# Attention scores of a graph network as columns, spread by stride-zero transposes

**Profile.** The page is one execution under the profiler, slowest core; times in us unless marked ns, Lnnn a source line. Parts: engine busy times, 40 slices in busy tenths (PEclk is TensorE's granted clock), DMA queues, the critical chain, the costliest instruction groups (busy, mean ns, idle before and its releaser), DMA issues.

```text
span 943.9 us, 16917 instructions
## 1 busy us (share of the span) xinstructions
PE 865.6 (92%) x6144; PEld 800.2 (85%) x6144; DVE 740.3 (78%) x1923; ACT 585.9 (62%) x1237; POOL 367.3 (39%) x384
## 2 busy tenths in 40 slices
PE   3587999999999999999999999999999999999864
PEld 3487999999989999989998899989999998998753
DVE  8655979797887979787897979787897979788624
ACT  4344575766757585767767575766758576664523
POOL 6333334254443425244433425344342424433111
PEclk9788999999999999999999999999999999999877
DMA  7010011111110111111001111111011110000000
GB/s 250 23 45 23 1 46 46 46 45 45 41 36 15 47 45 46 46 45 46 24 24 45 45 47 45 45 45 46 1 46 46 45 46 23 2 23 1 11 13 22
DMA packets 27649, 37.38 MB, mean 40 GB/s; under 512 B 944, under 2 KB 18736, under 8 KB 27568
## 3 DMA queue, kind: packets, MB, share of 16 engines
q1 hardware_dynamic: 27568, 36.31, 11.8%
HBM read 27.92 MB, written 8.39 MB: 38 GB/s over the span
## 4 chain that ended last, share of the span: by engine, by line
PE 44%; DVE 39%; ACT 11%; issue 4%; DMA 1%; POOL 1%; SPq 0%; POOLq 0%; ACTq 0%; DVEq 0%
PE sums L1040 21%; DVE prob L768 16%; PE proj L1000 16%; DVE z L784 4%; ACT xl L442 3%; DVE hn L936 3%; PE rows L1013 3%; DVE xb L806 2%; DVE elu L795 2%; DVE halves L713 2%; PE turn L1059 2%; PE turn L1097 1%; DVE split L748 1%; DVE neg L734 1%; ACT relu_row L463 1%
## 5 line engine op out<-in xcount | busy, mean ns | idle before, releaser
L1040 PE MATMUL sums<-y,prob 128*128 128x129 f32 x2048 | 263.9, 282 | 10.4 <-DVE prob L768 5.2
L1040 PEld LDWEIGHTS sums<-y,prob 128*128 128x128 f32 x2048 | 251.3, 196 | 22.1 <-issue 8.8
L1040 PE MATMUL sums<-xl,prob 128*128 128x256 f32 (+1 forms) x1024 | 240.9, 386 | 6.9 <-DVE prob L813 5.0
L768 DVE SCALAR_TENSOR_TENSOR prob<-rows,r,mask 128x512 f32<-128x512 f32 x320 | 223.4, 740 | 0.7 <-PE rows L1027 0.7
L1040 PEld LDWEIGHTS sums<-xl,prob 128*128 128x128 f32 x1024 | 189.5, 192 | 37.7 <-issue 5.9
L1000 PE MATMUL proj<-w,hT 128*128 128x292 f32 (+2 forms) x1152 | 163.8, 299 | 6.2 <-POOL hT L384 6.2
L1000 PEld LDWEIGHTS proj<-w,hT 128*128 128x128 f32 x1152 | 154.4, 195 | 9.8 <-POOL hT L384 6.9
L384 POOL TENSOR_TENSOR hT<-whole,hT 128x512 fp32r<-128x512 f32 x64 | 80.8, 1289 | 170.6 <-ACT hT L457 170.6
L393 POOL TENSOR_TENSOR y<-xl,y 128x512 f32<-128x512 f32 x64 | 65.1, 1049 | 208.2 <-ACT y L494 208.2
L442 ACT COPY xl<-proj 128x258 f32<-128x258 f32 (+2 forms) x256 | 96.2, 376 | 45.0 <-PE proj L1000 42.3
L384 POOL TENSOR_TENSOR h2T<-whole,h2T 128x512 fp32r<-128x512 f32 x64 | 82.0, 1281 | 81.7 <-ACT h2T L457 81.7
(11 more groups left out here) (95 smaller groups left out, 1154.5 us busy)
## 6 DMA issues: line engine op xcount, KB each, us to landing
adj_in<-in_adj SPq DMA_DIRECT2D x16, 1024.0 KB, 5.0
x_in<-in_x SPq DMA_DIRECT2D x16, 512.0 KB, 3.9
out_x<-o SPq DMA_DIRECT2D x16, 512.0 KB, 2.9
prob<-in_L_gnn_W SPq DMA_DIRECT2D x2, 512.0 KB, 7.2
o<-in_L_gnn_att_src SPq DMA_DIRECT2D x1, 256.0 KB, 4.7
o<-in_L_gnn_att_dst SPq DMA_DIRECT2D x1, 256.0 KB, 6.5
prob<-in_L_gnn_W SPq DMA_DIRECT2D x1, 256.0 KB, 9.2
small<-in_L_gnn_a SPq DMA_DIRECT2D x2, 128.0 KB, 8.1
```

The source lines that it names most:

```text
L768: nc.vector.scalar_tensor_tensor(out=into[:, c, :], in0=rows_b[k][:], scalar=sc.r[:, c, i:i + 1], in1=mask[b.slot][:, c, :], op0=ALU.max, ...
L1040: last = nc.tensor.matmul(sums_b[k][:, j * n:(j + 1) * n], weight[:, c, d * P:(d + 1) * P], y(c), start=(c == 0), stop=(c == NC - 1))
```

**Starting point.**

| what | value |
| --- | --- |
| time, median of 3 (lowest to highest) | 944.61 us (940.65 to 945.82) |
| the profiled execution: time, span | 945.75 us, 943.9 us |
| mean granted PE clock | 0.969; 1.00 in every 50 us stretch read between 100 and 690 us |
| busy share: PE, DVE, ACT, POOL | 92%, 78%, 62%, 39% |
| stretch 490 to 540 us: PE, DVE, ACT busy | 49.22, 41.86, 33.36 of 50 us |
| chain that ended last, by engine | PE 44%, DVE 39%, ACT 11%, issue 4% |
| from one step to the next (same point of the chain, 488.77 and 542.47 us) | 53.70 us |

**Task.**

```python
def gat_layer(x, mask, W, a_src, a_dst, bias, concat):
    xl = (x @ W).reshape(B, N, H, F)
    asrc = jnp.einsum('bnhf,hf->bnh', xl, a_src)
    adst = jnp.einsum('bnhf,hf->bnh', xl, a_dst)
    e = jax.nn.leaky_relu(asrc[:, :, None, :] + adst[:, None, :, :], 0.2)
    e = jnp.where(mask[..., None], e, NEG_INF)
    attn = jax.nn.softmax(e, axis=1)
    out = jnp.einsum('bsdh,bshf->bdhf', attn, xl)
    return (out.reshape(B, N, H * F) if concat else out.mean(axis=2)) + bias

h = relu(layernorm(x))
x = x + gat_layer(elu(gat_layer(h, mask, W1, ..., concat=True)), mask, W2, ..., concat=False)
h = relu(layernorm(x))
Wh = h @ W3;  s_i = Wh @ a[:256];  s_j = Wh @ a[256:]
e = where(adj > 0, leaky_relu(s_i[:, :, None] + s_j[:, None, :]), -9e15)
x = x + leaky_relu(einsum('bij,bjf->bif', softmax(e, axis=1), Wh))
```

**Change tried.** Scores stay in the columns that the projection made. DVE takes the maximum over the four chunks per partition, PE turns that column (read with stride zero, so that it fills 128 columns) into 128 columns of every partition, and DVE takes the maximum of those. DVE then forms the two differences on small column tiles, ACT takes the exponentials of the small tiles, and a column is spread over all partitions by four 128 by 128 transposes whose input is the column read with stride zero. The rows, the selector matrix, the ones matrix, the remainders and the shift matmuls are gone. The third attention's relative scores are spread without an exponential, as before. The score columns of the first projection are no longer 32 apart, so its second half is 264 columns wide and not 292. Code for an unused looped form of the pipeline is dropped also.

```diff
...
-W1_WIDTH = WIDE + 32 + HEADS
+W1_WIDTH = WIDE + 2 * HEADS
...
-ROWS = Ring(("shift3", "tail", 1), ("q3", "tail", 1), ("rows1", "front", 1), ("shift1", "front", 1),
-            ("q1_0", "front", 1), ("rows2", "back", 1), ("shift2", "back", 1), ("q2", "back", 1),
-            ("q1_1", "front", 1), ("q1_2", "front", 1), ("q1_3", "front", 1), ("rows3", "back", 1))
+ROWS = Ring(("row3", "tail", 1), ("peak1", "front", 1), ("q1_0", "front", 1), ("peak2", "back", 1), ("q2", "back", 1),
+            ("q1_1", "front", 1), ("q1_2", "front", 1), ("q1_3", "front", 1), ("peak3", "back", 1))
...
-                self.cols = sb(f"cols_{name}", [P, NC, P]) if heads == 1 else xl1[:, :, WIDE:W1_WIDTH]
-                self.neg = sb(f"neg_{name}", [P, 1])
-                self.diag = sb(f"diag_{name}", [P, HEADS])
-                self.split_at = 0 if name == "3" else 32
-                self.split = sb(f"split_{name}", [P, NODES], F32R)
+                self.peak = sb(f"peak_{name}", [P, heads])
+                self.top = sb(f"top_{name}", [P, heads])
                 self.rel = sb(f"rel_{name}", [P, NC, heads])
+                self.reach = sb(f"reach_{name}", [P, NC, heads])
+                self.q = sb(f"q_{name}", [P, NC, heads])
...
-            def relu_of_row(s, b, name, which, sc):
-                use, k = ROWS.use(s, "rows" + name)
-                act.wait_ge(diag_made[which], b.n + 1)
-                at = slice(sc.split_at, sc.split_at + sc.heads)
-                nc.scalar.activation(relu_row[at, :], rows_b[k][at, :], ACT.Relu, bias=sc.neg[at, :]).then_inc(rows_free, 1)
-            def q_row(s, b, name, which, sc):
-                use, _ = ROWS.use(s, "rows" + name)
-                at = slice(sc.split_at, sc.split_at + sc.heads)
-                act.wait_ge(rows_free, use + 1)
-                nc.scalar.activation(sc.split[at, :], relu_row[at, :], ACT.Exp, scale=-FALL)
-                nc.scalar.activation(row[at, :], relu_row[at, :], ACT.Exp, scale=-FALL).then_inc(row_made[which], 1)
-            def row3(s, part):
-                use, k = ROWS.last(s)
-                if part == 0:
-                    act.wait_ge(diag_made[2], s.tail.n + 1)
-                    nc.scalar.activation(sc3.split[0:1, :], rows_b[k][0:1, :], ACT.Identity, bias=sc3.neg[0:1, :])
-                else:
-                    nc.scalar.activation(row[0:1, :], rows_b[k][0:1, :], ACT.Identity, bias=sc3.neg[0:1, :]
-                                         ).then_inc(rows_free, 1)
+            def score_exps(b, which, sc, low):
+                act.wait_ge(reach_made[which], b.n + 1)
+                nc.scalar.activation(sc.q[:], sc.reach[:], ACT.Exp, scale=-FALL).then_inc(q_made[which], 1)
+                nc.scalar.activation(sc.r[:], sc.rel[:], ACT.Exp, scale=FALL)
+                nc.scalar.activation(low, sc.rel[:], ACT.Exp, scale=SLOPE).then_inc(r_made[which], 1)
...
-            def r_cols(s, name, which, sc, low):
-                use, _ = ROWS.use(s, "shift" + name)
-                act.wait_ge(rows_free, use + 1)
-                nc.scalar.activation(sc.r[:], sc.rel[:], ACT.Exp, scale=FALL)
-                nc.scalar.activation(low, sc.rel[:], ACT.Exp, scale=SLOPE).then_inc(r_made[which], 1)
...
-                    from_proj(s, "proj1", 0, xl1[:, 0, GROUP1[0]])
-                if s.tail:
-                    row3(s, 0)
-                if s.front:
-                    from_proj(s, "proj1", 1, xl1[:, 0, GROUP1[1]])
-                if s.tail:
-                    row3(s, 1)
-                if s.front:
+                    proj1(s, 0)
                     proj1(s, 1)
                 if s.tail:
-                    use, b = ROWS.use(s, "q3")
+                    use, b = ROWS.use(s, "row3")
...
-                    relu_of_row(s, s.front, "1", 0, sc1)
                 if s.back:
                     from_proj(s, "proj2", 0, xl2[:, 0, :])
                 if s.front:
-                    q_row(s, s.front, "1", 0, sc1)
+                    score_exps(s.front, 0, sc1, y1[:, :, :, HEAD_DIM])
...
-                    r_cols(s, "1", 0, sc1, y1[:, :, :, HEAD_DIM])
...
-                    relu_of_row(s, s.back, "2", 1, sc2)
-                    q_row(s, s.back, "2", 1, sc2)
+                    score_exps(s.back, 1, sc2, xl2[:, :, DIM:DIM + 1])
                 if s.tail:
                     low_sums(s, 1)
                 if s.back:
-                    r_cols(s, "2", 1, sc2, xl2[:, :, DIM:DIM + 1])
...
-            def rows_of(s, b, name, which, sc):
-                use, k = ROWS.use(s, "rows" + name)
+            def peak(s, name, which, src, sc):
+                use, _ = PROJ.use(s, "proj" + name, (2 * NC if which == 0 else NC) - 1)
+                dve.wait_ge(proj_free, use + 1)
+                nc.vector.tensor_reduce(sc.peak[:], src.rearrange("p c h -> p h c"), AX.X, ALU.max
+                                        ).then_inc(peak_made[which], 1)
+            def top(s, name, sc):
+                use, k = ROWS.use(s, "peak" + name)
                 dve.wait_ge(rows_full, use + 1)
-                h = sc.heads
-                settle(nc.vector.tensor_reduce(sc.neg[0:h, :], rows_b[k][0:h, :], AX.X, ALU.max, negate=True))
-                if which < 2:
-                    nc.vector.tensor_scalar(sc.neg[32:32 + h, :], sc.neg[0:h, :], -1.0, None, ALU.mult)
-                nc.vector.tensor_scalar(sc.diag[0:h, 0:h], ident[0:h, 0:h], sc.neg[0:h, :], None, ALU.mult
-                                        ).then_inc(diag_made[which], 1)
-            def split(s, b, which, sc):
-                if which < 2:
-                    dve.wait_ge(row_made[which], b.n + 1)
-                else:
-                    use, _ = ROWS.last(s)
-                    dve.wait_ge(rows_free, use + 1)
-                h, hi, lo = sc.heads, sc.split_at, 32 - sc.split_at
-                nc.vector.tensor_tensor(sc.split[lo:lo + h, :], row[hi:hi + h, :], sc.split[hi:hi + h, :].bitcast(F32),
-                                        ALU.subtract).then_inc(split_made[which], 1)
-            def shifted(s, name, sc):
-                use, k = ROWS.use(s, "shift" + name)
-                dve.wait_ge(rows_full, use + 1)
-                h = sc.heads
-                nc.vector.tensor_tensor(sc.rel[:], sc.cols[:, :, 0:h],
-                                        rows_b[k][:, None, 0:h].to_broadcast([P, NC, h]), ALU.add
-                                        ).then_inc(rows_free, 1)
+                nc.vector.tensor_reduce(sc.top[:], rows_b[k][:, 0:sc.heads * P].rearrange("p (h n) -> p h n", h=sc.heads),
+                                        AX.X, ALU.max).then_inc(rows_free, 1)
+                dve.wait_ge(rows_free, use + 1)
+            def scores1(s):
+                top(s, "1", sc1)
+                above = sc1.top[:, None, :].to_broadcast([P, NC, HEADS])
+                n = settled[0] = settled[0] + 1
+                nc.vector.tensor_tensor(sc1.reach[:], xl1[:, :, WIDE + HEADS:W1_WIDTH], above, ALU.add
+                                        ).then_inc(dve_settled, 1)
+                nc.vector.tensor_tensor(sc1.rel[:], xl1[:, :, WIDE:WIDE + HEADS], above, ALU.subtract)
+                dve.wait_ge(dve_settled, n)
+                nc.vector.tensor_scalar(sc1.reach[:], sc1.reach[:], 0.0, None, ALU.max).then_inc(reach_made[0], 1)
+            def scores2(s):
+                top(s, "2", sc2)
+                nc.vector.tensor_scalar(sc2.rel[:], xl2[:, :, DIM:DIM + 1], sc2.top[:], None, ALU.subtract)
+                nc.vector.tensor_scalar(sc2.reach[:], xl2[:, :, DIM + 1:DIM + 2], sc2.top[:], 0.0, ALU.add, ALU.max
+                                        ).then_inc(reach_made[1], 1)
+            def scores3(s):
+                top(s, "3", sc3)
+                nc.vector.tensor_scalar(sc3.rel[:], xl3[:, :, DIM:DIM + 1], sc3.top[:], None, ALU.subtract
+                                        ).then_inc(reach_made[2], 1)
+                settle(nc.vector.tensor_scalar(low_col[:], xl3[:, :, DIM + 1], sc3.top[:], 0.0, ALU.add, ALU.max))
+                settle(nc.vector.tensor_scalar(low_col[:], low_col[:], -FALL, None, ALU.mult))
...
-            def columns(name, s, src, sc):
-                which = int(name) - 1
-                use, _ = PROJ.use(s, "proj" + name, NC - 1)
-                dve.wait_ge(proj_free, use + 1)
-                nc.vector.tensor_copy(sc.cols[:, :, 0:1], src[:, :, DIM:DIM + 1])
-                nc.vector.tensor_copy(sc.cols[:, :, 32:33], src[:, :, DIM + 1:DIM + 2]).then_inc(cols_made[which], 1)
...
-                    split(s, s.tail, 2, sc3)
-                    use, k = ROWS.use(s, "shift3")
-                    dve.wait_ge(rows_full, use + 1)
-                    nc.vector.tensor_scalar(low_col[:], sc3.cols[:, :, 32], rows_b[k][:, 0:1], 0.0,
-                                            ALU.subtract, ALU.max).then_inc(rows_free, 1)
-                    dve.wait_ge(rows_free, use + 1)
```

(131 more changed lines are left out.)

31 lines of the change are left out of this document (7 added, 24 removed).

**After the run.** Run time went down by 3.0%.

The changed kernel takes 914.31 us (median of 4, 913.86 to 915.84) against 942.63 us before (940.61 to 945.82): a ratio of 0.9699, 95% interval 0.9664 to 0.9735, or 28 us less. The profiled executions are 912.2 and 943.9 us long (914.34 and 945.75 us as timed), so the traces show 31.7 us; the one of the kernel before is 3.1 us above that kernel's median.

The account below looks back on a forecast made before the run. PE, busy 49.2 of 50 us in mid-run, was taken to bound the kernel. From 944.6 us, 0.7 us a step (about 11 us over sixteen) and 6 us at the pipeline's ends came off: 928 us, 80% range 914 to 943 us.

Parts of the forecast that it names:

- the ends: Pipeline fill and drain: of waits of 7.3 and 5.6 us for maximum and spread, the column form keeps half, 6 us less.
- PE's own work: PE's matmuls and transposes in each step: about 0.6 us a step less, from spreads, score transposes, shift matmuls and narrower matmuls.
- the six spreads: Spreads over all partitions on PE: each becomes four transposes instead of one matmul, 0.7 us a step more.
- Weight loads at half rate: Stride-zero weight loads on PE at half rate: 3.3 us a step more, ending near 980 us; slower by over 0.5%: 0.11.
- three shift matmuls: Matmuls on PE that the change removes, estimated at about 0.11 us each: 0.3 us a step less.
- The narrower projection: The first projection's 24 wider matmuls on PE lose 28 of 292 columns: some 0.3 us a step less.
- Shorter waits at the third attention: PE's waits there: one small reduction replacing two copies saves 0.2 us, a shorter route to the spread another 0.3 us.
- The new stall: PE waits about 0.8 us a step for DVE's maximum of the first attention's scores, queued behind other DVE work.
- Lighter queues: Less work queued on ACT and DVE gives back some 0.4 us in PE's other waits in each step.

**Why the prediction was right in direction and too small.**

**Main cause.** With the scores kept in columns PE had some 0.7 us less work of its own in each step, each chain from projected scores to spread weights was shorter, and long instructions were gone from ACT's and DVE's queues ahead of what PE waits for. In mid-run this gave 1.10 us a step, 14.4 us in 13 steps. While the pipeline filled and drained it gave 17.4 us between the two profiled runs (by an estimate 14 us between the medians, as the profiled run of the kernel before was 3.1 us above its median). There PE stood 8.5 us less, 2.8 us are less work of its own, and 6 us, an estimate, go with a higher granted clock. The prediction was 928 us against a measured 914.31 us; the range of 914 to 943 us held it only just.

**The step that failed: the ends, where the pipeline fills and drains.** The prediction gave them 6 us beside the gain of each step, from half of 12.9 us that PE stood waiting for the maximum and the spread. With the 0.7 us a step that it gave to all sixteen steps, it put some 9 us in the 13 mid-run steps and 8 us at the ends, where 14.4 and 17.4 us were measured. Two things were mis-sized. The waits for maximum and spread fell to 3.1 us, a quarter and not half, and PE's idle time at the ends fell by 8.5 us in all. And the clock was put at nothing. Where the second attention runs for the first time, from the last copy of its projection to the spread, the chain shrank from 7.6 to 4.1 us. Before:

```profile
81.81 0.38 ACT L442 COPY xl<-proj 128x258 f32<-128x258 f32 x1 [0.93 <-PE proj L1000]
...
87.06 0.58 PE L1020 MATMUL rows<-diag,ones 128*128 128x1 f32 x2 [3.23 <-DVE diag L737]
...
87.50 2.07 PE L1040 MATMUL sums<-y,prob 128*128 128x129 f32 x8
...
89.74 0.80 PE L1027 MATMUL rows<-split,pick 128*128 128x512 f32 x1 [0.17 <-DVE split L748]
```

And after:

```profile
77.12 0.37 ACT L398 COPY xl<-proj 128x258 f32<-128x258 f32 x1 [1.50 <-PE proj L899]
...
81.60 0.65 PE L916 MATMUL rows<-ident,q 128*128 128x128 f32 x4 [0.36 <-ACT q L418]
...
82.08 1.06 PE L933 MATMUL sums<-y,prob 128*128 128x129 f32 x8
```

Before, PE stood for 3.23 us, the granted clock fell to 0.50 (1.2 GHz) at 86.2 us, and eight matmuls of the sums took 2.07 us; after, where PE stood in this chain for 0.73 us at most at a time, the clock stayed at 1.00 and the same eight took 1.06 us. So a shorter chain may pay twice at the ends. That chain length costs PE's time there is supported by a run of its own: with an idle load of ACT and DVE moved from behind the score work onto the score chain, which lengthens each chain by 2.0 to 2.6 us, filling and draining took 8.4 us more, 7.7 of them with PE idle. Whether shorter chains alone raised the clock wasn't isolated.

**PE's own work, foretold as 0.6 us a step less.** It is some 0.7 us less. Four stride-zero transposes hold PE for as long as ordinary ones, 0.35 us where a projection follows and 0.44 us where sums follow, so that the six spreads cost 0.45 us more a step and not 0.7. Weight loads at half rate, which the prediction named as the strongest way to a slower kernel (near 980 us), did not occur: one took 139 ns on average against 140 to 148 ns for ordinary ones. With six transposes for the maxima put back the step grew by 0.64 us and the kernel took 924.08 us, so PE's work in this stretch is paid in full. Each of the three shift matmuls that went (they spread the maximum) had held PE 0.14 us, where the prediction's estimate was 0.11. The narrower projection, foretold at 0.3 us, gave 0.16 us: with the columns 32 apart again the step was 52.76 us against 52.60 us.

**Shorter waits at the third attention, foretold as 0.2 and 0.3 us.** Counted from the start of the third attention's projection in a mid-run step, PE is 0.63 us ahead of the kernel before once it has turned the maxima, and 1.20 us ahead after the spread. Three transposes (0.31 us), a shift matmul (0.14 us) and 24 narrower matmuls (0.08 us of the 0.16), less 0.03 us for the dearer spread, leave about 0.7 us for the waits: a little more than foretold.

**The new stall, foretold as 0.8 us.** It is there: PE waits 0.66 us for DVE's maximum of the first attention, and its lead falls from 1.30 to 0.43 us, about what was foretold. With that maximum moved ahead of the masking the wait went, but the kernel took 923.03 us, and in its trace POOL started before DVE's mask maxima, these took 3.94 us in a step, and PE waited 0.88 us further on. That this is the whole reason was not tested.

**Lighter queues, foretold as 0.4 us.** The sign and size fit (PE's lead grows by some 0.3 us at the copies of the second projection), but the reason was too coarse. It is the place and not the amount. Eight 1x512 exponentials on ACT and three 1x512 subtractions on DVE added to each step left it at 52.54 us in places where the engines are idle, and made it 54.37 us behind the score work (921.53 and 944.70 us in all). Behind the score work they delay the copies that free PE's projection banks. In the kernel before, the weight loads of the second projection stood idle for 6.2 us, nearly all for such copies; after the change for 1.2 us, and with the load behind the score work for 14.3 us:

```profile
L1000 PEld LDWEIGHTS proj<-w,h2T 128*128 128x128 f32 x768 | 97.2, 193 | 6.2 <-ACT xl L442 6.1
```
```profile
L899 PEld LDWEIGHTS proj<-w,h2T 128*128 128x128 f32 x768 | 96.0, 192 | 1.2 <-POOL h2T L340 1.2
```
```profile
L936 PEld LDWEIGHTS proj<-w,h2T 128*128 128x128 f32 x768 | 96.1, 192 | 14.3 <-ACT xl L401 12.9
```

**The sum.** In mid-run 0.7 us a step was foretold and 1.10 measured: 0.1 us more from PE's own work, 0.2 from the waits at the third attention, 0.1 less from the queues, and 0.2 us that aren't assigned. At the ends some 8 us were foretold and 17.4 measured between the profiled runs, or 14 between the medians: a factor of about two.

**What to carry to other kernels.**

In a pipeline that runs few rounds (here sixteen), price the length of each dependent chain at fill and drain on its own, by walking it in the first and last step. Split each part of the run into PE's busy and idle time: idle time is what the chains cost, and busy time that shrinks with the same matmuls points at the clock. To judge work taken from engines that aren't the bottleneck, ask what is queued behind it: the same load was free in mid-run in idle places (7 us in all, at the drain) and cost 30 us elsewhere. And an engine that gets its data earlier also starts earlier, perhaps ahead of a neighbour that it then holds up.

**What the runs showed of the hardware.**

POOL and DVE get in each other's way. DVE's bf16 maximum of two 128x128 tiles takes 221 ns on average where it runs before POOL's 128x512 multiplications (the kernel before), 404 ns where it meets the start of them (the changed kernel), and 982 ns where it runs under them (with an idle load of ACT and DVE behind the score work); POOL's multiplications then take about 1.1 us each. The Trainium skill, "SBUF — State Buffer", section "Who interferes with whom", says that a DVE instruction with two inputs in SBUF contends with a POOL instruction that reads SBUF, calls the pair of ports that the two share an exclusive lock, and says that the order of issue decides who is held up. The traces agree: behind POOL, four maxima take 3.89 us and 3.94 us, close to one POOL instruction for each.

In the changed kernel this collision seems nearly free: with the idle load of ACT and DVE in idle places the maxima took 216 ns again, and the step was 52.54 us in place of 52.60 us. The load could have cost what the maxima gave back, so this isn't shown by itself.

A column read with stride zero as the stationary input of a transpose loads as fast as a full tile (135 to 139 ns on average against 140 to 148 ns). Spreading a 512-long row by one 512-column matmul holds PE mostly 0.31 to 0.33 us and at most 0.42 us, by four such transposes 0.35 us where a projection follows and 0.44 us where sums follow.

While the pipeline filled and drained the granted clock was at its lower level for some 58 us before and 38 us after (estimates from the mean granted clocks of the two levels), and in mid-run never.
